# Layer 1's attention scores: stacked high and low queries against doubled high keys, and a wide scan product

### What is the reference?

```python
# layer 0, after its attention: a scan over the 2048 tokens
def step(s, u_t):
    s = jax.nn.silu(s @ A.T) + u_t
    return (s, s)
_, states = jax.lax.scan(step, zeros((batch, 64)), U.transpose(1, 0, 2))
# layer 1: H, D_K = 16, 64; Q is layer 0's output, K = V = ctx_1024 (2, 154, 512)
q = (Q @ Wq + bq).reshape(b, lq, H, D_K)
k = (K @ Wk + bk).reshape(b, lk, H, D_K)
scores = jnp.einsum('bqhd,bkhd->bhqk', q, k) / jnp.sqrt(jnp.float32(D_K))
scores = jnp.where(mask[:, None, None, :] == 0, -jnp.inf, scores)
alpha = jax.nn.softmax(scores, axis=-1)
out = jnp.einsum('bhqk,bkhd->bqhd', alpha, v).reshape(b, lq, H * D_V)
out = out @ Wo + bo + Q
return _layernorm(out, gamma, beta)
```

### What was edited?

- Layer 1 keeps the queries of a pair as three stacks of 128 rows: head 0's high over its low part, head 1's low over its high part, and both heads' high parts as before. ScalarE writes the high parts into all three (one instruction over a broadcast), and VectorE writes the low parts over the other head's rows with two instructions of 64 partitions each.
- The high keys are no longer block-diagonal: `other_rows` puts a head's high keys under the other head's rows as well, so that high x high and low x high of one head are one pass of 154 columns. The scores are then one pass of 308 columns (high queries, low keys) and two of 154. The low keys stay block-diagonal.
- The copies of the keys are made by VectorE in the stage between the layers, and by two more DMAs per pair for the second batch.
- The scan's matmul has 128 stationary columns (`aa` twice) instead of 64; the tile with the last keys of both batches (`cT_rest`) is 128 columns wide instead of 64, its contents twice. The raw mask is loaded into the mask's own tile.

```diff
--- before.py
+++ after.py
@@ -198,7 +198,7 @@
             ident=sb("ident", [P, P], F32),
             hu=sb("hu", [P, BATCH, CHUNK, 1 + CHUNKS], F32),
-            aa=sb("aa", [P, STATE], F32),
+            aa=sb("aa", [P, 2 * STATE], F32),
             cc=sb("cc", [P, D], F32),
@@ -270,6 +270,11 @@
     return nc.vector.scalar_tensor_tensor(out=dst, in0=x, scalar=bias, in1=high.bitcast(F32), op0=ALU.add, op1=ALU.subtract)
+def other_rows(l, u, e):
+
+    return l["kbd"][HD * (1 - e):HD * (1 - e) + HD, 0, u, 0, KEYS * e:KEYS * e + KEYS]
+
+
 def by_batch(x):
     return x[:, 0:CW].rearrange("p (b k) -> p b k", b=BATCH)[:, :, 0:KEYS]
@@ -304,7 +309,9 @@
     x = bank[:, 0:KC * 2 * GAP].rearrange("p (k c) -> p k c", k=KC)
     for b in range(BATCH):
         nc.scalar.activation(ct[:, :, SECOND * b + MAIN:SECOND * (b + 1)], x[:, :, GAP * b:GAP * (b + 1)], ACT.Copy)
-    return nc.scalar.activation(rest[:], x, ACT.Copy)
+    for again in range(rest.shape[2] // (2 * GAP)):
+        last = nc.scalar.activation(rest[:, :, 2 * GAP * again:2 * GAP * (again + 1)], x, ACT.Copy)
+    return last
 def context_tile(ct, rest, group, k):
@@ -464,7 +471,8 @@
                     rows = slice(HD * e, HD * e + HD)
                     last = keys_high(nc, by_batch(x[rows, :]), bqk[rows, KC + i:KC + i + 1], head_keys(l0, i, e, 0, slice(0, BATCH)))
             elif kind == "aa":
-                last = nc.scalar.activation(keep["aa"][:], x[:, 0:STATE], ACT.Copy)
+                for e in range(2):
+                    last = nc.scalar.activation(keep["aa"][:, STATE * e:STATE * (e + 1)], x[:, 0:STATE], ACT.Copy)
             elif kind == "wprogT":
                 last = nc.scalar.activation(wpt[:], x[0:64, :], ACT.Copy)
             elif kind == "mean":
@@ -690,12 +698,12 @@
     sto, stq = staging[:].rearrange("p (k n) -> p k n", n=D), staging[:].rearrange("p (k n) -> p k n", n=W)
     late = stk.rearrange("p (s a) (u x) -> p u s a x", a=2, x=P)[:, :, :, :, 0:KEYS // 2]
     k_dram = l1["kbd_dram"]
-    ct, ct_rest = sb("cT", [P, KC, CW], F32), sb("cT_rest", [P, KC, 2 * GAP], F32)
+    ct, ct_rest = sb("cT", [P, KC, CW], F32), sb("cT_rest", [P, KC, P], F32)
     rest = sb("values_rest1", [P, D], F32R)
     bv = [l1["gamma"], l1["beta"]]
     ones = sb("ones1", [P, 1], F32)
-    mask_in = sb("mask_int", [P, BATCH, KEYS], I32)
+    mask_in = l1["mask"][:].bitcast(I32)
     ends = sb("ends", [STATE, BATCH, CHUNKS], F32)
     diff, limit, good = sb("diff", [STATE, BATCH, CHUNKS], F32), sb("limit", [STATE, 1], F32), sb("good", [STATE, 1], F32)
     flag = sb("unsettled", [1, 1], I32)
@@ -769,7 +777,7 @@
         def scan_step(moving, s):
             pe.wait_ge(h_ready, s + 1)
-            nc.tensor.matmul(bank[Z][0:STATE, 0:BATCH * CHUNKS].rearrange("p (b c) -> p b c", b=BATCH), aa[:], moving,
+            nc.tensor.matmul(bank[Z][:, 0:BATCH * CHUNKS].rearrange("p (b c) -> p b c", b=BATCH), aa[:], moving,
                              start=True, stop=True).then_inc(z_ready, 1)
         def before(t):
@@ -874,6 +882,7 @@
             for e in range(2):
                 rows = slice(HD * e, HD * e + HD)
                 keys_low(nc, x[rows, 0:KEYS], bk[rows, i:i + 1], head_keys(l1, i, e, 1, 0), head_keys(l1, i, e, 0, 0))
+                nc.vector.tensor_copy(other_rows(l1, i, e), head_keys(l1, i, e, 0, 0).bitcast(F32))
             keys_low(nc, x[:, SECOND:SECOND + KEYS].rearrange("p (a x) -> p a x", a=2), bk[:, i:i + 1],
                      late[:, i, 1].bitcast(F32R), late[:, i, 0].bitcast(F32R)).then_inc(keys_kept, 1)
@@ -910,7 +919,7 @@
         nc.vector.tensor_copy(ends[:], state(CHUNK - 1)).then_inc(ends_kept, 1)
         dve.wait_ge(small_in, SMALL)
         step.then(nc.vector.tensor_scalar(l1["nbq"][:], l1["nbq"][:], -SCALE, None, ALU.mult))
-        nc.vector.tensor_scalar(l1["mask"][:], mask_in[:], 0, MASKED, ALU.is_equal, ALU.mult)
+        nc.vector.tensor_scalar(l1["mask"][:], mask_in, 0, MASKED, ALU.is_equal, ALU.mult)
         dve.wait_ge(bv_in, 16 * 2)
         dve.wait_ge(zeroed, 5)
         keep_values(FIRST_VALUES)
@@ -954,7 +963,11 @@
     xt = [sb(name(f"xT_{x}"), [P, KC, BLOCK], F32R) for x in ("high", "low")]
     cat = [sb(name(f"catT_{x}"), [P, CATS, BLOCK], F32R) for x in ("high", "low")]
     pt = [sb(name(f"probsT_{x}"), [P, 2, 3, BLOCK], F32R) for x in ("high", "low")]
-    qt = [sb(name(f"qT_{x}"), [P, QUERIES, BLOCK], F32R) for x in ("high", "low")]
+    if layer == 0:
+        qt = [sb(name(f"qT_{x}"), [P, QUERIES, BLOCK], F32R) for x in ("high", "low")]
+    else:
+
+        qs = sb(name("qT_stacks"), [P, QUERIES, 3, BLOCK], F32R)
     probs = sb(name("probs"), [P, PROBS, PW], F32)
     normed = sb(name("normed"), [P, NORMED, 3 * P], F32)
     least = sb(name("least"), [P, 4, 2], F32)
@@ -1019,6 +1032,8 @@
                 for e in range(2):
                     sp.dma_start(head_keys(l, u, e, slice(0, 2), 0).bitcast(F32),
                                  l["kbd_dram"][HD * e:HD * e + HD, u].rearrange("p s a x -> p s (a x)")).then_inc(keys_in[u], 16)
+                    sp.dma_start(other_rows(l, u, e).bitcast(F32),
+                                 l["kbd_dram"][HD * e:HD * e + HD, u, 0].rearrange("p a x -> p (a x)")).then_inc(keys_in[u], 16)
             elif it.kind == "LR":
                 after(sp, s["out_ready"], it.nth - ring_tiles + 1)
                 after(sp, s["out_normed"], it.nth - ring_tiles + 1)
@@ -1072,10 +1087,19 @@
                 after(pe, s["exp_done"], it.nth - 1)
                 resident = batch_of(block_of(n)) if layer == 0 else 0
                 if layer and j == 0 and block_of(n) == BLK_PER_BATCH:
-                    pe.wait_ge(keys_in[n % per_block], 16 * 2)
-                product(nc, S[it.nth % 2][:, 0:PAIRW], [q[:, n % QUERIES, P * j:P * j + P] for q in qt],
-                        [l["kbd"][:, resident, n % per_block, part, :] for part in range(2)], start=True, stop=True).then_inc(
-                    s["scores_ready"], 1)
+                    pe.wait_ge(keys_in[n % per_block], 16 * 4)
+                high, low = (l["kbd"][:, resident, n % per_block, part, :] for part in range(2))
+                bank_S = S[it.nth % 2]
+                if layer == 0:
+                    product(nc, bank_S[:, 0:PAIRW], [q[:, n % QUERIES, P * j:P * j + P] for q in qt], (high, low),
+                            start=True, stop=True).then_inc(s["scores_ready"], 1)
+                else:
+                    q = qs[:, n % QUERIES, :, P * j:P * j + P]
+                    nc.tensor.matmul(bank_S[:, 0:PAIRW], q[:, 2, :], low, start=True, stop=False)
+                    for e in range(2):
+                        last = nc.tensor.matmul(bank_S[:, KEYS * e:KEYS * e + KEYS], q[:, e, :], high[:, KEYS * e:KEYS * e + KEYS],
+                                                start=False, stop=(e == 1))
+                    last.then_inc(s["scores_ready"], 1)
             elif it.kind == "PT":
                 side = it.nth % NORMED
                 pe.wait_ge(s["probs_normed"], it.nth + 1)
@@ -1132,7 +1156,10 @@
                 u = n % per_block
                 act.wait_ge(s["Q_filled"], n + 1)
                 after(act, s["scores_ready"], TILES * (n - QUERIES + 1))
-                nc.scalar.activation(qt[0][:, n % QUERIES, :], bank_of["Q", n, 0][:, 0:BLOCK], ACT.Identity,
+                x = bank_of["Q", n, 0][:, 0:BLOCK]
+                if layer:
+                    x = x.unsqueeze(1).to_broadcast([P, 3, BLOCK])
+                nc.scalar.activation(qs[:, n % QUERIES] if layer else qt[0][:, n % QUERIES, :], x, ACT.Identity,
                                      bias=l["nbq"][:, u:u + 1]).then_inc(s["q_high"], 1)
             elif it.kind == "PH":
                 act.wait_ge(s["pt_filled"], it.nth + 1)
@@ -1221,6 +1248,14 @@
             elif it.kind == "QL":
                 u = n % per_block
                 dve.wait_ge(s["q_high"], n + 1)
+                if layer:
+                    for e in range(2):
+                        rows, others = (slice(HD * x, HD * x + HD) for x in (e, 1 - e))
+                        last = nc.vector.scalar_tensor_tensor(out=qs[others, n % QUERIES, e, :], in0=bank_of["Q", n, 0][rows, 0:BLOCK],
+                                                              scalar=l["nbq"][rows, u:u + 1], in1=qs[rows, n % QUERIES, 2, :].bitcast(F32),
+                                                              op0=ALU.add, op1=ALU.subtract)
+                    last.then_inc(s["Q_drained"], 1)
+                    continue
                 nc.vector.scalar_tensor_tensor(out=qt[1][:, n % QUERIES, :], in0=bank_of["Q", n, 0][:, 0:BLOCK],
                                                scalar=l["nbq"][:, u:u + 1], in1=qt[0][:, n % QUERIES, :].bitcast(F32),
                                                op0=ALU.add, op1=ALU.subtract).then_inc(s["Q_drained"], 1)
```

### What does the profiler show before the change?

One profiled execution on the slowest core, in us unless ns is written; L12 is line 12 of the kernel. 1 busy time (PEld: TensorE's weight loads), 2 busy tenths in 40 slices (PEclk: granted clock), 3 DMA queues, 4 the chain that ended last, 5 costly groups with the idle time before them and its releaser, 6 DMA issues.

```text
span 1275.6 us, 27587 instructions
## 1 busy us (share of the span) xinstructions
PE 1219.0 (96%) x8323; PEld 1088.9 (85%) x8323; DVE 875.9 (69%) x2868; ACT 727.4 (57%) x2515; POOL 756.2 (59%) x1437
## 2 busy tenths in 40 slices
PE   3989999999999959899999999999999999999996
PEld 2689999999999944389999999999999999999995
DVE  3768777777777624866776676777677677767764
ACT  1366666666666624166665655666566566656662
POOL 5257878878877750034645655664665566466556
PEclk8989999999999989999999999999999999999999
DMA  8034222222121122320001100101110010011000
GB/s 229 34 123 147 68 67 68 60 69 72 52 75 59 51 102 87 46 67 1 20 16 34 35 10 26 35 21 40 49 34 10 26 34 16 20 34 34 10 9 34
DMA packets 44846, 64.56 MB, mean 51 GB/s; under 512 B 14773, under 2 KB 17077, under 8 KB 44701
## 3 DMA queue, kind: packets, MB, share of 16 engines
q1 hardware_dynamic: 41580, 62.56, 15.9%
q10 hardware_dynamic: 3121, 0.25, 0.2%
HBM read 44.76 MB, written 18.04 MB: 49 GB/s over the span
## 4 chain that ended last, share of the span: by engine, by line
PE 56%; POOL 0%; DVE 0%; ACT 0%; DMA 0%; POOLq 0%; issue 0%
PE bank L188 15%; PE bank L190 15%; PE bank L189 15%; PE bank L1084 7%; PE bank L1052 2%; PE bank L1095 1%; PE bank L1094 1%; PE bank L1045 1%; DMA ring_l<-x_dram 0%; DVE ring_l L1232 0%; DVE xT_low_l L1189 0%; POOLq L239 0%; ACT L1157 0%; POOL ring_l L1301 0%; POOL ring_l L1305 0%
## 5 line engine op out<-in xcount | busy, mean ns | idle before, releaser
L1276 POOL TENSOR_TENSOR normed_l<-probs_l,inv_l 128x256 f32<-128x256 f32 x384 | 235.4, 613 | 352.3 <-DVE inv_l L1216 346.5
L1157 ACT ACTIVATE probs_l<-bank,least_l 128x154 f32<-128x154 f32 x768 | 291.1, 390 | 6.9 <-DVE least_l L1204 3.6
L1140 ACT ACTIVATE probsT_high_l<-bank 128x384 fp32r<-128x384 f32 x384 | 189.2, 493 | 145.3 <-PE bank L1084 144.2
L1220 DVE TENSOR_TENSOR probsT_low_l<-bank,probsT_high_l 128x384 fp32r<-128x384 f32 x384 | 211.3, 550 | 45.4 <-ACT probsT_high_l L1140 44.3
L188 PE MATMUL bank<-xT_high_l,wq_high 128*128 128x256 f32 x768 | 232.6, 303 | 4.0 <-DVE xT_low_l L1189 4.0
L190 PE MATMUL bank<-xT_high_l,wq_low 128*128 128x256 f32 x768 | 217.4, 283 | 0.0
L189 PE MATMUL bank<-xT_low_l,wq_high 128*128 128x256 f32 x768 | 217.1, 283 | 0.0
L1209 DVE CUSTOM_DVE_ANT_0 bank<-bank,mask 128x154 f32<-128x154 f32 x512 | 152.2, 339 | 67.1 <-PE bank L190 67.1
L1084 PE MATMUL bank<-ident,normed_l 128*128 128x128 f32 x1152 | 187.9, 272 | 0.0
L188 PE MATMUL bank<-wo_high,catT_high_l 128*128 128x512 f32 x384 | 161.2, 420 | 2.5 <-DVE ring_l L1232 2.5
L1084 PEld LDWEIGHTS bank<-ident,normed_l 128*128 128x128 f32 x1152 | 144.7, 140 | 20.4
(11 more groups left out here) (197 smaller groups left out, 2928.2 us busy)
## 6 DMA issues: line engine op xcount, KB each, us to landing
fresh<-in_x_dram SPq DMA_DIRECT2D x32, 256.0 KB, 2.8
ring_l<-in_x_dram SPq DMA_DIRECT2D x32, 256.0 KB, 3.0
x_dram<-out_l SPq DMA_DIRECT2D x32, 256.0 KB, 2.1
ring_l<-x_dram SPq DMA_DIRECT2D x32, 256.0 KB, 2.8
y_dram<-ring_l SPq DMA_DIRECT2D x32, 256.0 KB, 2.0
room<-in_W_qkv_dram SPq DMA_DIRECT2D x3, 1024.0 KB, 12.7
room<-in_Wk_dram SPq DMA_DIRECT2D x1, 2048.0 KB, 8.4
room<-in_Wv_dram SPq DMA_DIRECT2D x1, 2048.0 KB, 8.0
```

What stands on the lines that cost most here:

```text
L1140: nc.scalar.activation(pt[0][:, n % 2, :, P * j:P * j + P], by_chunk(PT[it.nth % 2], 3), ACT.Copy).then_inc(s["pt_high"], 1)
L1157: last = nc.scalar.activation(probs[:, it.nth % PROBS, SECOND * h:SECOND * h + KEYS], S[it.nth % 2][:, KEYS * h:KEYS * h + KEYS], ACT.Exp, ...
L1220: nc.vector.tensor_tensor(low, by_chunk(PT[it.nth % 2], 3), high.bitcast(F32), ALU.subtract).then_inc(s["pt_split"], 1)
L1276: nc.gpsimd.tensor_tensor(y[:, 0:2 * P].rearrange("p (h k) -> p h k", h=2), mains, by.unsqueeze(2).to_broadcast([P, 2, MAIN]), ALU.mult)
```

### How fast was the old version?

| | |
|---|---|
| median of three runs | 1279.38 us |
| profiled execution, its time | 1277.37 us |
| its span | 1275.6 us |
| granted TensorE clock, mean | 0.986 |
| busy: TensorE, its weight loads | 96%, 85% |
| busy: VectorE, ScalarE, GpSimd | 69%, 57%, 59% |
| weight load of a Q pass (float32r, 128 columns) | 191 ns, mean |
| weight load of a transpose (float32, 128 columns) | 140 ns, mean |
| layer 0, 60 to 430 us: TensorE busy | 364.99 of 370.00 us |
| scan stage and its edges, 460 to 520 us: TensorE busy, granted clock | 50.45 of 60.00 us, 0.91 |
| layer 1, 560 to 900 us: TensorE busy, granted clock | 339.95 of 340.00 us, 1.00 |

### What happened to the run time?

New time over old: 0.9876, so faster.

| | before | after |
|---|---|---|
| median | 1278.88 us (4 runs) | 1263.12 us (1261.56 to 1263.48, 4 runs) |
| profiled execution, its time and span | 1277.37, 1275.6 us | 1263.23, 1261.4 us |
| ScalarE, VectorE busy | 57%, 69% | 62%, 76% |

The ratio is 0.9876 with a 95% interval of 0.9859 to 0.9893: 15.8 us less. The forecast of 1267 us and its direction held. The gain came from two places of about the same size, and the forecast had only one of them.

What follows compares the result with a forecast made beforehand. The prediction took TensorE's distance between passes in layer 1 as the bound: 1279.4 us, less 15 for shorter score passes, plus 3 (2 for late releases, 1 for the scan's stage), gives 1267 us, range 1246 to 1286.

Steps and rivals of the forecast that it cites:

- TensorE sets the pace of layer 1: Layer 1: TensorE is busy for all 340.00 us of the stretch, so the distance between passes counts; VectorE 240.38, ScalarE 206.73.
- A floor of 0.11 us for a short pass, and 15 us saved on TensorE: Layer 1 scores: weight loads limit short passes to 0.11 us; each saves 0.03, 256 x 2 x 0.03 = 15 us.
- two rows: Profile rows of TensorE's stream: a transpose of 128 columns at 0.08 us, a pass of 256 columns at 0.12 us.
- Short float32r passes at four times the time per column, the way to a slower kernel: Layer 1 scores: 154 columns take about 0.26 us, 0.12 more than now; about 1340 us; chance of slower 0.18.
- The longer query split costs 2 us: Layer 1, 128 pairs: VectorE +0.48 us, ScalarE at least +0.4 us each; VectorE about 80% busy, late releases lose 2 us.
- The stage between the layers loses 1 us: Scan stage: sixteen copies on VectorE, wider loads and two more key transfers per pair lose about 1 us.
- The sum: Whole kernel: 1279.4 - 15 + 3 = 1267 us, from passes saved against split and stage losses.

### Why the forecast held, and which of its steps failed

The change made the kernel 15.8 us faster (1278.88 to 1263.12 us) for two reasons of the same size. Half of it is the scan's matmul, whose stationary went from 64 to 128 columns: TensorE no longer changes the width of its stationary between a scan pass and the products beside it. With that part alone the kernel took 1270.61 us, 7.8 us less than the kernel before (1278.38 us beside it). The other half is the two score passes of 154 columns instead of 308: with the scan narrow and the scores changed it took 1270.65 us, 7.7 us less. This second half is a balance: the shorter passes save about 15 us, and the longer split of the queries, which they need, costs 7 of them.

- **TensorE sets the pace of layer 1: right in the main, not to the last 7 us.** It counted as busy through the whole stretch (330.00 of 330.00 us after), and a block of layer 1 went from 44.8 to 44.0 us. But a cheaper split on the other engines, with the same passes on TensorE, brought a block to 43.8 us and the whole kernel 7.0 us lower. The busy time hides such waits, as it counts each pass to the end of its way through the array.
- **A floor of 0.11 us for a short pass, and 15 us saved on TensorE: right in size, with some luck.** The forecast chose 0.11 us between two rows, and it misread one of them. Two short passes and what they push onto the next product cost 0.22 us where two long ones cost 0.28, 0.96 us in a block of 16 score tiles, 15 us in 16 blocks. With the short passes cut to 76 columns the kernel took 1262.63 us and a block still 44.0 us, so there is a floor per pass, the same for 154 and for 76 columns. That it comes from loading weights fits the trace, in which no load of the score and output products starts less than 108 ns behind the one before; it is argued, as no run changed the loads. The Trainium skill, "TensorE: Matmul & The Clock Gate", section "LDWEIGHTS (loading the stationary operand)", gives the number of stationary columns divided by 1.2 in nanoseconds, which is 107 ns for 128 columns. The distance of 0.11 us between two loads agrees with it; a single load lasts longer in the trace, 0.19 us. The row misread is that of the transposes, from which the forecast took 0.08 us as the lower bound. Three transposes and the pass of 308 columns behind them take 0.47 us together (702.89 to 703.36 in the changed kernel), and such a pass alone takes 0.14, so a transpose costs 0.11 us as well: the pass behind starts early, and makes up for it by holding 0.22 us. The distance between two starts gave the cost of a pass only where the passes before and behind were of the same kind.
- **Short float32r passes at four times the time per column, the way to a slower kernel: did not happen.** The forecast put it at 0.26 us for 154 columns; from its own row, 0.14 us for 308 columns, it comes to 0.28. Measured were 0.11 us, and 76 columns cost the same.
- **The longer query split costs 2 us: right in kind, too small.** It took 483 ns twice on VectorE and 901 ns on ScalarE, near the forecast, and VectorE was busy for 83% where about 80% was forecast. But with the old split in its place the kernel took 1256.14 us, 7.0 us less. VectorE at 83% has a fixed order of work, and the low parts of the next block's tokens now stand behind a split of 0.98 us; the first Q pass of a block waits 0.2 us for them, 3 us in 16 blocks. The rest falls at the start of the layer, where one such wait alone was 0.84 us; in the profiled executions the layer's first two blocks took about 5 us longer than with the old split. Which of the two engines' longer work costs how much stays open. Being under 100% busy did not make the work free.
- **The stage between the layers loses 1 us: the step that failed.** The forecast counted wider loads and sixteen more copies there, and no gain. The stage became 8 us shorter: from its third scan step on it took 56.3 us in both kernels with the narrow scan and 48.5 to 48.6 in those with the wide one, whatever the scores were. In 24 of 32 scan steps a stationary of 64 columns stood between products with 128, and each such step took 0.34 us longer than with equal widths (1.85 against 1.51 us with keys, 1.64 against 1.29 with values). The kernel before had shown it in its own trace: in its last scan steps, where the product beside the scan also had 64 columns, a step already took 1.29 us. Between different widths the next weights began to load only when their own pass started; between equal ones they loaded 0.21 us ahead. The wider loads cost nothing that can be seen. The Trainium skill, "TensorEngine Tiling (Array Packing)", section "Key Properties", says that a change of tiling mode drains TensorE, and its section "When to Use Tiling" has column tiling for a stationary of at most 64 columns; the steps of 1.64 against 1.29 us, and the loads that come late, agree with such a drain, though no run shows which mode a pass used.
- **The sum: right by two misses that partly cancel.** The forecast was -15 +2 +1 = -12 us; measured in parts it is about -15 for the passes (with the old split and the wide scan the kernel took 14.5 us less than with the wide scan alone, 1256.14 against 1270.61 us), +7 for the split and -8 for the stage. That 1267 us came so close to 1263.12 is therefore luck: the split was 5 us dearer than forecast, and the stage 9 us cheaper.

### What carries over to other kernels?

Look at a whole step in the timeline, not at the columns of its passes: where neighbours on TensorE have stationaries of different widths, padding the narrow one to 128 columns can shorten the step, even though it computes rows that nobody reads. Cutting moving columns pays only down to the floor of a pass, here 0.11 us with 128 stationary columns; below it the time moves onto the next pass, so price a group of passes together with the one behind it. And ask of every engine that gets more work, busy to 100% or not, whose input now stands behind that work in its fixed order.

### What did the runs show of the hardware that was not expected?

- A change between 64 and 128 stationary columns and back cost TensorE 0.34 us at full clock, with float32 passes: 1.64 against 1.29 us for a step with the same moving columns. Narrow beside narrow and wide beside wide took the same 1.29 us. At a change of width the weights loaded with their own pass (both at 524.16 us), else 0.21 us ahead of it (515.15 and 515.36 us).
- Float32r passes of 154 and of 76 moving columns cost the same 0.11 us in a stream of passes with 128 stationary columns, the time they move onto the pass behind included.
- On VectorE, 64 partitions of 256 elements took 483 ns, 128 partitions 480 ns; writing them to the other half of the partitions added nothing that shows.
- ScalarE wrote three copies of 256 elements from one broadcast source in 901 ns, one copy in 474 ns: 214 ns for each copy more.
